# A new order of work in the front, six pieces split ahead of the layers, and new item lists for the engines

**Profile.** The page is one execution under the profiler, slowest core; times in us unless marked ns, Lnnn a source line. Parts: engine busy times, 40 slices in busy tenths (PEclk is TensorE's granted clock), DMA queues, the critical chain, the costliest instruction groups (busy, mean ns, idle before and its releaser), DMA issues.

```text
span 414.1 us, 9177 instructions; the slowest of 8 cores (410.5 to 414.1 us)
## 1 busy us (share of the span) xinstructions
PE 385.9 (93%) x3040; PEld 320.0 (77%) x3040; DVE 296.3 (72%) x895; ACT 287.5 (69%) x797; POOL 226.1 (55%) x253
## 2 busy tenths in 40 slices
PE   2975889999999999999999999999999999999867
PEld 2563667987978987978888878888878888879756
DVE  1233997887786887787877697777797877868412
ACT  3352486894885995877966978966968948939602
POOL 1267757674825895437875465774476674323000
PEclk9988999999999999999999999999999999999979
DMA  7886310323381222573202772004871024500000
GB/s 199 227 261 222 125 57 2 116 65 103 114 293 35 84 65 103 141 268 116 63 2 104 244 265 78 2 2 139 247 275 27 2 53 135 172 14 15 13 2 13
DMA packets 17838, 46.19 MB, mean 112 GB/s; under 512 B 3136, under 2 KB 5248, under 8 KB 17792
## 3 DMA queue, kind: packets, MB, share of 16 engines
q1 hardware_dynamic: 16704, 44.75, 34.3%
q10 hardware_dynamic: 1088, 0.85, 0.8%
HBM read 42.19 MB, written 0.26 MB: 103 GB/s over the span
## 4 chain that ended last, share of the span: by engine, by line
PE 79%; DVE 7%; ACT 2%; issue 2%; POOL 1%; POOLq 0%; ACTq 0%; DVEq 0%
PE ring L825 22%; PE ring L933 16%; PE acc L898 10%; PE acc L947 8%; PE ring L867 5%; PE ring L838 4%; PE score L852 3%; PE mix L883 3%; PE score L856 2%; PE mix L885 2%; PE ring L909 1%; PE mix L886 1%; DVE probs L1150 1%; PE ring L918 1%; DVE mid L1166 1%
## 5 line engine op out<-in xcount | busy, mean ns | idle before, releaser
L356 POOL TENSOR_TENSOR weights_low<-raw_weights,weights_high 128x512 fp32r<-128x512 f32 x72 | 97.9, 1377 | 43.5 <-ACT weights_high L351 43.3
L994 ACT ACTIVATE probs<-probs,shift 128x128 f32<-128x128 f32 x192 | 74.9, 393 | 8.9 <-DVE shift L1150 8.8
L933 PE MATMUL ring<-xnT,weights_whole 128*128 128x128 f32 x576 | 70.2, 282 | 0.9 <-ACT xnT L1018 0.9
L933 PEld LDWEIGHTS ring<-xnT,weights_whole 128*128 128x128 f32 x576 | 68.7, 198 | 2.5 <-ACT xnT L1018 1.5
L825 PE MATMUL ring<-weights_high,xs_high 128*128 128x512 f32 x144 | 62.7, 435 | 1.0 <-DVE xs_low L1097 1.0
L1150 DVE CUSTOM_DVE_ANT_0 probs<-score,const,query_scale 128x128 f32<-128x128 f32 x192 | 56.3, 345 | 3.1 <-PE score L857 2.3
L825 PE MATMUL ring<-weights_low,xs_high 128*128 128x512 f32 x144 | 57.5, 399 | 0.0
L825 PE MATMUL ring<-weights_high,xs_low 128*128 128x512 f32 x144 | 57.2, 397 | 0.0
L976 ACT ACTIVATE with_sin<-ring 128x512 f32<-128x512 f32 x48 | 28.5, 593 | 35.4 <-PE ring L825 24.3
L1053 POOL TENSOR_SCALAR sums_sq<-sums_sq 128x8 f32<-128x8 f32 x48 | 14.4, 299 | 70.5 <-DVE sums_sq L1113 68.9
L898 PE MATMUL acc<-weights_whole,oT 128*128 128x256 f32 x192 | 45.9, 382 | 1.1 <-ACT oT L1010 1.1
(11 more groups left out here) (126 smaller groups left out, 743.5 us busy)
## 6 DMA issues: line engine op xcount, KB each, us to landing
raw_weights<-in_weights SPq DMA_DIRECT2D x36, 512.0 KB, 7.2
weights_whole<-in_weights SPq DMA_DIRECT2D x18, 512.0 KB, 4.3
weights_whole<-in_weights SPq DMA_DIRECT2D x24, 384.0 KB, 4.7
v_mid<-v SPq DMA_DIRECT2D x24, 128.0 KB, 2.3
weights_whole<-in_weights SPq DMA_DIRECT2D x6, 256.0 KB, 6.6
const<-in_const SPq DMA_DIRECT2D x1, 512.0 KB, 15.6
scales<-in_qk_scales SPq DMA_DIRECT2D x1, 384.0 KB, 17.5
wk_mem<-in_mem_wk ACTq DMA_DIRECT2D x1, 256.0 KB, 4.3
```

The source lines that it names most:

```text
L356: eng.tensor_tensor(low, raw, high.bitcast(FP32), ALU.subtract).then_inc(self.low_made, 1)
L933: last = pe.matmul(up_block(m, kind, j)[1], w[:, h, at:at + P], xnT[:, h, :], start=(h == 0), stop=(h == HALVES - 1))
L994: last = act.activation(probs[:, G % 2, h, :], probs[:, G % 2, h, :], ACT.Exp, bias=shift[:, G % 2, h:h + 1], scale=-1.0, accum_out=sums[: ...
```

**Timings so far.**

| what | value |
| --- | --- |
| time, median of 3 executions (lowest to highest) | 416.96 us (415.83 to 435.09) |
| the profiled execution | 415.95 us, span 414.1 us on its slowest core |
| spans of the eight cores | 410.5 to 414.1 us |
| busy share of the span: TensorE, VectorE, ScalarE, GpSimd | 93%, 72%, 69%, 55% |
| end of the norm that feeds the stack; first instruction of the first layer | 35.52 us; 36.04 us |
| first score matmul of the cross-attention | 24.78 us |
| one piece of 128x512 split: ScalarE's cast, GpSimd's subtraction (means over the kernel) | 621 ns, 1377 ns |

**Computes.**

```python
# memory: K = xn @ W_K;  reads = gelu(K @ W1.T) @ W2.T
# cross:  q = xn @ Wq + bq;  k = ctx @ Wk + bk;  v = ctx @ Wv + bv
#         softmax(q @ k.T * 256**-0.5) @ v
# stack, 6 layers, 16 heads of 64, window of 64:
def attn_layer(x, Wqkv, qs, ksc, Wo):
    qkv = x @ Wqkv
    q = l2norm(q) * qs; k = l2norm(k) * ksc        # then rotary tables with a scale
    out = local_attention(q, k, v)                 # each window looks at itself and the one before
    return out @ Wo
def ffn_layer(x, g, bln, W1, b1, W2, b2):          # behind shift_tokens
    a, gate = jnp.split(layernorm(x) @ W1 + b1, 2, -1)
    return a * gelu(gate) @ W2 + b2
```

**Modification.** In `front`, TensorE runs the memory's hidden matmul before the first half of the keys and the reads before the second half; the two halves of the keys go to different PSUM tiles and are read one by one; half of the values moves ahead of the fold of Wq with the keys, the other half stays behind the scores. GpSimd does both of the first two roots before its first split, waits for the second normalisation, and splits six pieces instead of nine; ScalarE spreads its casts of the six differently and calls exp once on a dummy column after gelu. The params have another layout in HBM, the scales of layer 0 load apart from the others, and the order of the first loads changes. In `layers` the lists of all engines and of the load queue are new; the matmuls of a step are the same. The lists are cut here to the openings of three of them.

```diff
@@ -58,7 +58,7 @@
 PIECES = 2
 LAYER_PIECES = SPLIT_CHUNKS * PIECES
 
-FRONT_PIECES = 9
+FRONT_PIECES = 6
 
 
 ONE_GATE = 16.0
@@ -74,185 +74,185 @@
 PE_START = [
-    ("input", 0), ("unit", 0, 0, Q), ("unit", 0, 0, K), ("unit", 0, 1, Q), ("turn", 0, 0, Q), ("unit", 0, 0, V), ("unit", 0, 1, K),
-    ("input", 1), ("turn", 0, 0, K), ("unit", 0, 1, V), ("scores", 0, 0), ("turn", 0, 1, Q), ("unit", 1, 0, Q), ("turn", 0, 1, K),
...
+    ("input", 0), ("unit", 0, 0, Q), ("unit", 0, 0, K), ("unit", 0, 1, Q), ("turn", 0, 0, Q), ("unit", 0, 0, V), ("input", 1),
+    ("unit", 0, 1, K), ("turn", 0, 0, K), ("unit", 0, 1, V), ("scores", 0, 0), ("turn", 0, 1, Q), ("unit", 1, 0, Q), ("turn", 0, 1, K),
...
 ACT_START = [
-    ("split", 0, 9), ("input", 0), ("split", 0, 10), ("unit", 0, 0, Q), ("split", 0, 11), ("unit", 0, 0, K), ("unit", 0, 1, Q),
...
+    ("split", 0, 6), ("input", 0), ("split", 0, 7), ("split", 0, 8), ("unit", 0, 0, Q), ("split", 0, 9), ("split", 0, 10),
+    ("unit", 0, 0, K), ("unit", 0, 1, Q), ("unit", 0, 0, V), ("turn", 0, 0, Q), ("split", 0, 11), ("unit", 0, 1, K), ("turn", 0, 0, K),
...
 POOL_START = [
...
-    ("norm", -4), ("tables", 0), ("rotate", -2, 1, K), ("split", 0, 3), ("split", 0, 4), ("split", 0, 5), ("split", 0, 6),
-    ("split", 0, 7), ("rotate", -2, 1, Q), ("split", 0, 8), ("split", 0, 9), ("rotate", -1, 0, Q), ("split", 0, 10),
-    ("rotate", -1, 0, K), ("rotate", -1, 1, K), ("tables", 1), ("split", 0, 11), ("norm", -3), ("rotate", -1, 1, Q),
-    ("rotate", 0, 0, Q), ("rotate", 0, 0, K), ("rotate", 0, 1, K), ("rotate", 0, 1, Q), ("norm", -2), ("split", 2, 0),
...
+    ("tables", -2), ("split", 0, 0), ("tables", -1), ("tables", 0), ("split", 0, 1), ("split", 0, 2), ("rotate", -1, 0, Q),
+    ("rotate", -1, 0, K), ("split", 0, 3), ("rotate", -1, 1, K), ("split", 0, 4), ("split", 0, 5), ("split", 0, 6), ("split", 0, 7),
+    ("rotate", -1, 1, Q), ("split", 0, 8), ("rotate", 0, 0, Q), ("split", 0, 9), ("rotate", 0, 0, K), ("split", 0, 10),
+    ("split", 0, 11), ("rotate", 0, 1, K), ("rotate", 0, 1, Q), ("tables", 1), ("rotate", 1, 0, Q), ("split", 2, 0), ("norm", -1),
...
@@ -384,6 +384,7 @@
         probs = sb("front_probs", [P, TILES, TOKENS])
         probsT = sb("front_probsT", [P, TILES, TOKENS])
         stats = sb("front_stats", [P, TILES, 6])
+        early = sb("early", [P, 1])
         moments = sb("front_moments", [P, TILES, 2])
         rstd = sb("front_rstd", [P, TILES])
         top, shift, sums, inverse = (sb(f"front_{name}", [P, TILES]) for name in ("top", "shift", "sums", "inverse"))
@@ -392,6 +393,7 @@
             ctx.enter_context(nc.psum_tensor(f"front_{name}", [P, 2, DIM], FP32))
             for name in ("fold_wqk", "k_probs", "v_b", "turn_probs", "turn_cross", "read_cross", "hid_read_score", "score_b"))
         turn_b, read_b, scores_b = (turn_probs, turn_cross), (read_cross, hid_read_score), (score_b, hid_read_score)
+        keys_b = (k_probs[:, 0, :], score_b[:, 1, :])
         probs_b, cross_b = (k_probs, turn_probs), (read_cross, turn_cross)
 
         x_in, ident_in, fold_in, read_in = sem("x_in"), sem("ident_in"), sem("fold_in"), sem("read_in")
@@ -405,7 +407,7 @@
         score_ready, topped, shifted = sem("score_ready"), sem("topped"), sem("shifted")
         exp_done, inverted = sem("front_exp_done"), sem("inverted")
         probs_turned, probs_out, cross_ready, cross_added = sem("front_probs_turned"), sem("probs_out"), sem("cross_ready"), sem("cross_added")
-        half_set = sem("half_set")
+        half_set, exp_loaded = sem("half_set"), sem("exp_loaded")
         block = ctx.enter_context(nc.Block())
         ident = T["const"][:, IDENT_AT:IDENT_AT + P]
         x2 = T["x2"]
@@ -419,17 +421,20 @@
             sp.dma_start(ident, D["const"][:, IDENT_AT:IDENT_AT + P]).then_inc(ident_in, 16)
             sp.dma_start(w2t_mem[:], D["mem_w2t"]).then_inc(read_in, 16)
             sp.dma_start(bqk[:], D["cross_bqk"]).then_inc(bqk_in, 16)
-            W.load(sp, 0, 0)
             sp.dma_start(wqt[:], halves("cross_wqt")).then_inc(wq_in, 16)
             sp.dma_start(wv[:], halves("cross_wv")).then_inc(wv_in, 16)
             sp.dma_start(bv[:], D["cross_bv"].broadcast_to([P, DIM])).then_inc(bv_in, 16)
-            for at in range(1, 4):
+            for at in range(3):
                 W.load(sp, 0, at)
             sp.dma_start(T["const"][:, IDENT_AT + P:CONST_COLS], D["const"][:, IDENT_AT + P:CONST_COLS]).then_inc(T["const_loaded"], 16)
-            sp.dma_start(T["scales"][:], D["qk_scales"].rearrange("l a (b c) -> l a b c", b=2).unsqueeze(0)
-                         .broadcast_to([P, DEPTH, 2, 2, HEAD_DIM // 2])).then_inc(T["scales_loaded"], 16)
-            sp.dma_start(T["params"][:], D["params"].rearrange("l p n -> p l n")).then_inc(T["params_loaded"], 16)
-            for at in range(4, LAYER_CHUNKS):
+            sp.dma_start(T["params"][:], D["params"]).then_inc(T["params_loaded"], 16)
+            scales_in = D["qk_scales"].rearrange("l a (b c) -> l a b c", b=2)
+            sp.dma_start(T["scales"][:, 0:1], scales_in[0:1].unsqueeze(0).broadcast_to([P, 1, 2, 2, HEAD_DIM // 2])).then_inc(T["scales_loaded"], 16)
+            for at in range(3, SPLIT_CHUNKS):
+                W.load(sp, 0, at)
+            sp.dma_start(T["scales"][:, 1:DEPTH], scales_in[1:DEPTH].unsqueeze(0)
+                         .broadcast_to([P, DEPTH - 1, 2, 2, HEAD_DIM // 2])).then_inc(T["later_scales_loaded"], 16)
+            for at in range(SPLIT_CHUNKS, LAYER_CHUNKS):
                 W.load(sp, 0, at)
 
             sp.wait_ge(T["const_loaded"], 16)
@@ -448,7 +453,7 @@
             def keys(m):
 
                 for h in range(HALVES):
-                    last = pe.matmul(k_probs[:, m, :], wk[:, h, m * P:(m + 1) * P], ctxT[:, h, :], start=(h == 0), stop=(h == HALVES - 1))
+                    last = pe.matmul(keys_b[m], wk[:, h, m * P:(m + 1) * P], ctxT[:, h, :], start=(h == 0), stop=(h == HALVES - 1))
                 last.then_inc(k_ready, 1)
 
 
@@ -461,23 +466,31 @@
             pe.wait_ge(ident_in, 16)
             for t in range(TILES):
                 turn(0, t)
-            pe.wait_ge(ctx_in, 32)
-            keys(0)
 
             pe.wait_ge(fold_out, 1)
             pe.wait_ge(turn_out, TILES)
             for h in range(HALVES):
                 last = pe.matmul(hid_read_score[0:MEMORY, 0, :], hidden_w[:, h, :], xnT[:, h, :], start=(h == 0), stop=(h == HALVES - 1))
             last.then_inc(hid_ready, 1)
-            keys(1)
+            pe.wait_ge(ctx_in, 32)
+            keys(0)
 
             pe.wait_ge(read_in, 16)
             pe.wait_ge(hid_act, 1)
             for t in range(TILES):
                 pe.matmul(read_b[t][:, 0, :], hidT[:, t * P:(t + 1) * P], w2t_mem[:], start=True, stop=True).then_inc(read_ready, 1)
-
+            keys(1)
+
+            def values(t):
+
+                for h in range(HALVES):
+                    last = pe.matmul(v_b[:, t, :], ctxT[:, h, t * P:(t + 1) * P], wv[:, h, :], start=(h == 0), stop=(h == HALVES - 1))
+                last.then_inc(v_ready, 1)
+
+            pe.wait_ge(wv_in, 16)
+            values(0)
             pe.wait_ge(wq_in, 16)
-            pe.wait_ge(k_out, 1)
+            pe.wait_ge(k_out, HALVES)
             for h in range(HALVES):
                 for m in range(HALVES):
                     last = pe.matmul(fold_wqk[:, h, :], wqt[:, m, h * P:(h + 1) * P], kT[:, m, :], start=(m == 0), stop=(m == HALVES - 1))
@@ -493,6 +506,7 @@
             for t in range(TILES):
                 turn(1, t)
 
+            pe.wait_ge(read_added, TILES)
             score_bias(1)
             pe.wait_ge(wqk_out, 1)
             for t in range(TILES):
@@ -500,12 +514,7 @@
                 for h in range(HALVES):
                     last = pe.matmul(scores_b[t][:, 0, :], xnT[:, h, t * P:(t + 1) * P], wqk[:, h, :], start=False, stop=(h == HALVES - 1))
                 last.then_inc(score_ready, 1)
-
-            pe.wait_ge(wv_in, 16)
-            for t in range(TILES):
-                for h in range(HALVES):
-                    last = pe.matmul(v_b[:, t, :], ctxT[:, h, t * P:(t + 1) * P], wv[:, h, :], start=(h == 0), stop=(h == HALVES - 1))
-            last.then_inc(v_ready, 1)
+            values(1)
             for t in range(TILES):
 
                 pe.wait_ge(exp_done, t + 1)
@@ -535,18 +544,19 @@
                 turn(0, t)
             act.wait_ge(hid_ready, 1)
             act.activation(hidT[:], hid_read_score[0:MEMORY, 0, :], ACT.Gelu).then_inc(hid_act, 1)
+            act.wait_ge(half_set, 1)
+            act.activation(early[:], T["half"][:, 0:1], ACT.Exp).then_inc(exp_loaded, 1)
             act.wait_ge(bqk_in, 16)
-            act.wait_ge(k_ready, HALVES)
             for m in range(HALVES):
-                last = act.activation(kT[:, m, :], k_probs[:, m, :], ACT.Identity, bias=bqk[:, HALVES + m:HALVES + m + 1])
-            last.then_inc(k_out, 1)
-            for piece in range(4):
```

(44 more changed lines are left out.)

215 lines of the change are left out of this document (115 added, 100 removed).

**Effect.** The edit hardly moved the run time (-0.25%).

The kernel takes 415.62 us (median of 20 executions) against 417.19 us before (20 executions). The ratio, over undisturbed executions, is 0.9975, 95% interval 0.9963 to 0.9986: about 1.0 us faster, where 4 us were forecast.

The account below looks back on a forecast made before the run. TensorE was taken to bound the kernel from 60 to 390 us. 416.0 - 4.0 (front) - 0.5 (lists) + 0.5 (moved pieces) = 412.0 us, range 408 to 416.5.

Parts of the forecast that it names:

- the 4.0 us that were forecast: Front, before the first layer: its reordered chain of short steps was to end 4.0 us earlier.
- the term for the new item lists: Layers: with TensorE busy 29.9 of 30 us, new lists only win or lose small gaps; 0.5 us gain.
- The forecast's way to a slower kernel: First tile's roots delayed by 4.1 us of splits, lists opening 2 us gaps: 418 us; slower by over 2% had 0.04.
- the hidden matmul ahead of the keys: Front, TensorE: the memory's hidden matmul starts about 9.3 us instead of 12.48, bringing the reads 3.0 us earlier.
- Applying the second norm without GpSimd beside it: Front: the normalisation, no longer beside GpSimd's splits, was to save 1.9 us (2.62 us, against 0.74 before any split).
- where 3.3 were forecast: Front: scores start at 21.5 instead of 24.78 us; TensorE binding lets about 3.3 of 4.9 us arrive.
- Behind the scores: Front, stretch after the scores: half of the values leaves it, for 0.7 us.
- The moved pieces: First layer's start: three split pieces, 1.38 us of GpSimd and 0.62 us of ScalarE each, charged 0.5 us.
- the strongest rival: First layer: 4.1 us of splits delay the first tile's roots by as much, eating the front's gain; part of the 418 us case.

**Why the prediction was wrong.**

**The main cause.** The front became 3.3 us shorter, close to the 4.0 us that were forecast, but the new item lists made the first tile of the first layer 2.3 us longer. From the first to the second split of a tile's input, the stretch, it took 14.34 us before and 16.60 us after (mean of the cores), so the second tile starts only 1.0 us earlier, and the kernel is 1.0 us faster (ratio 0.9975, 0.9963 to 0.9986). With the new lists alone, on the old front, the same stretch took 15.80 us on cores with 3.4 us of low TensorE clock and 17.08 us on cores with 6.8 us, what the whole change shows to a hundredth, and the kernel was 0.71% slower than before.

**What in the lists.** VectorE's new order reduces the key's squares before it rotates the query. The squares need the key's product from TensorE, so the rotation, the transposes behind it and all that follows wait for that product, and for the clock at which it is made. With VectorE's items of the first tile back in their old order the stretch was 15.37 us at either amount of low clock, and the kernel was 0.62% faster than before. That this one exchange within the order does it is read from the traces: after the change the rotation ended 1.96 us later behind the first reduction at 6.8 us of low clock and 0.48 us later at 3.4, and the old order took off 1.70 and 0.42 us.

The other 1.04 us above 14.34 stayed, with the new front and with the old front and its nine pieces. GpSimd's new list has its last three splits of the first layer behind roots, and two of them run beside VectorE's scaling and rotation, which take 1.15 and 1.77 us there instead of 0.68 us each. That this order makes the 1.04 us is likely but was not tested by itself.

**The step that failed** is the term for the new item lists. It was sized from the full stretches from 60 us on, where TensorE is busy 29.9 of 30 us, as a gain of 0.5 us. But lists also order the fill of the pipeline between 36 and 60 us, where TensorE is not full and any item out of place is on the path. There they cost 2.3 us. The forecast's way to a slower kernel did have lists that open gaps of 2 us, but beside 4.1 us of splits that delay the first roots, and with the new lists these cost nothing. From the second tile on they are near neutral: 0.6 us lost to the last attention sum and 0.6 us won behind it.

**The front** was read rightly in kind, and its sum was about right (3.3 us between the two profiles; 4.2 us between the mean of four profiles with the old front and that of seven with the new one), but its parts were not. On the slowest core the hidden matmul ahead of the keys brought the reads 2.3 us earlier (16.39 to 14.09 us) where 3.0 were forecast, as the fold before them began 1.0 us later, with its load, and the turned tokens were ready 0.8 us later. Applying the second norm without GpSimd beside it took 0.74 us instead of 2.62, as forecast. The scores started at 23.24 us, 1.5 us earlier, and 1.0 us earlier in the mean of the cores, where 3.3 were forecast.

Behind the scores 0.7 us were forecast, and the time from the first score product to the last norm fell from 10.01 to 8.15 us on the slowest core and from 10.39 to 8.15 us in the mean. On the slowest core 1.0 us of this is that the two products of the scores had run partly at the low clock (2.91 us, after 1.89). On four other cores it is a wait that the forecast did not see: GpSimd's last root stood behind its ninth split, which waited for its weights to arrive, so the root started 1.0 to 3.0 us after its input was ready. With six pieces it starts after 0.1 us on every core. So the smaller number of pieces, which the forecast only charged, shortened the front by 1.1 us in the mean of the cores. The layer's first instruction came 3.4 us earlier on the slowest core.

On the slow norm, the Trainium skill, SBUF — State Buffer, section "Who interferes with whom", says that a `tensor_scalar` of VectorE can take the port pair that it shares with GpSimd, and that a two-input operation from SBUF meets GpSimd's reads there. The trace agrees in both: 2.62 against 0.74 us for the norm, and 1.45 against 0.69 us for a rotation beside a split.

**The moved pieces** were charged 0.5 us and, as the strongest rival, 4 us. With the new lists they cost nothing: with the three subtractions cut from 3.75 to 0.57 us in all, the stretch stayed at 15.80 and 17.09 us. (That kernel was no faster than before, ratio 1.0003, since the zeros that it writes on GpSimd in their place made VectorE's first norm 1.83 us long instead of 0.74.) With the old lists the new front lost all that it had won (stretch 18.09 us, ratio 0.9995), so the lists had to change with them; but they were changed in more than that.

**TensorE's clock** was not in the prediction. TensorE stands idle from 28.8 to 32.7 us at the end of the front and is then granted 0.50 of its clock. Six matmuls that nothing reads, put into that gap, kept it at 1.00 on seven of eight cores; the stretch fell to 14.58 us and the kernel ran 0.89% faster than before, 2.7 us faster than after the change. Of the low clock's cost with the new lists, 1.27 us belong to the step from 3.4 to 6.8 us and are due to the lists; the 1.2 us of its first 3.4 us are not. They lie ahead of VectorE's first reduction, 4.08 us behind the first split of the input with low clock and 2.81 us without, and the 4.08 us are the same before the change. The low clock is no new cost by itself: before the change six cores had 3.4 to 3.7 us of it within the stretch and two had 6.3 to 6.5, and all took 14.34 us. VectorE's old order kept the slow product off the path, and with it put back the stretch was 15.37 us at either amount. So the six matmuls should help the kernel before as well, which no run tried. The Trainium skill, TensorE: Matmul & The Clock Gate, section "What's actually happening", says that an idle TensorE falls to 1.2 GHz and returns to 2.4 GHz under sustained work, and the granted clock of these windows agrees.

**What to carry to other kernels.**

A new order of items has to be priced twice: where the bound engine is full it moves little, but in the fill of the first tile each item put ahead of one on the path costs its own wait. Before two items are exchanged on an engine, ask which producer each waits for, and keep the one whose input is there first in front. A gain in the front is booked only where the next stage takes it over; read the start of the second tile, not of the first. And a small operation on the path that stands behind a bulk one in its engine's order takes over that one's wait for its load: here a root waited up to 3.0 us for weights that it does not read.
